# A message-passing layer: a pair's statistics one step ahead, x in three buffers, and TensorE's second layers moved between first layers

## What was changed

- The statistics of pair j + 2 are made in the step of pair j (before: pair j + 1). `rs` and `shift` have two buffers, x three, and GpSimd's `xb` (x plus bias) two.
- ScalarE normalises A at the start of a joint step, and B around the edges' hidden copies; `high_ea` comes later.
- TensorE's order in a joint step was: first layers of edges, A, B; transposes and sums of A; transposes of edges; second layers of edges and A; transposes and sums of B; second layer of B. It becomes: first layers of edges and A; second layer of edges; first layer of B; second layer of A; transposes and sums of A; transposes of edges; transposes and sums of B; second layer of B.
- VectorE does the edge results between the marks of A and B, and the results of A before A's low parts. In an edge step it inverts and normalises half a group before the results of the group before.
- GpSimd does a group's gathers in a row, then both adds for the next pair.
- At the start VectorE looks for the windows' starts before it splits weights, and prepares the first group before `dst_f` and the second weights; ScalarE runs one square root early; GpSimd does its constants before the first gathers.

The core of the diff:

```diff
@@ -102,15 +103,15 @@
         square = sb("square", [P, ST])
         spread = sb("spread", [P, ST])
         sd = sb("sd", [P, ST])
-        rs = sb("rs", [P, ST])
-        shift = sb("shift", [P, ST])
+        rs = [sb(f"rs{b}", [P, ST]) for b in range(2)]
+        shift = [sb(f"shift{b}", [P, ST]) for b in range(2)]
         hi = [sb(f"hi{r}", [P, parts[r], G], F32R) for r in range(3)]
         lo = [sb(f"lo{r}", [P, parts[r], G], F32R) for r in range(3)]
         ea_hi = [sb(f"ea_hi{b}", [P, G], F32R) for b in range(2)]
         ea_lo = [sb(f"ea_lo{b}", [P, G], F32R) for b in range(2)]
         hid = [sb(f"hid{r}", [P, C, G]) for r in range(3)]
-        xin = [None] + [[sb(f"xin{r}{b}", [P, T, D]) for b in range(2)] for r in (1, 2)]
-        xb = [None] + [sb(f"xb{r}", [P, T, D]) for r in (1, 2)]
+        xin = [None] + [[sb(f"xin{r}{b}", [P, T, D]) for b in range(3)] for r in (1, 2)]
+        xb = [None] + [[sb(f"xb{r}{b}", [P, T, D]) for b in range(2)] for r in (1, 2)]
         win = [None] + [sb(f"win{r}", [P, T, ROW]) for r in (1, 2)]
         hot = [None] + [sb(f"hot{r}", [P, T, P]) for r in (1, 2)]
         res = [None] + [sb(f"res{r}", [P, T, D]) for r in (1, 2)]
...
@@ -204,10 +205,14 @@
             return 2 * j + r - 1
 
 
+        def pair_of(n):
+            j = n - FIRST + 1
+            return j if 0 <= j < NJ else None
+
         def stats_turn(j, fast):
-            if fast or j == 0:
-                return j + FIRST
-            return EG + j - 1
+            if fast or j < 2:
+                return j + FIRST - 1
+            return EG + j - 2
 
         def blocks(r):
             return slice(0, 2 * T) if r == 0 else slice((r + 1) * T, (r + 2) * T)
...
@@ -256,9 +264,9 @@
                 sp.dma_start(ea_in[e % 2][:, :], ea_t[:, e * G:(e + 1) * G]).then_inc(ea_loaded[e % 2], 16)
 
             def load_x(r, j):
-                wait(sp, normed[r], (j - 1) * T)
-                wait(sp, xb_set[r], j - 1)
-                sp.dma_start(xin[r][j % 2][:, :, :], tile_of(x_tiles, tile_no(r, j))).then_inc(x_loaded[r][j % 2], 16)
+                wait(sp, normed[r], (j - 2) * T)
+                wait(sp, xb_set[r], j - 2)
+                sp.dma_start(xin[r][j % 3][:, :, :], tile_of(x_tiles, tile_no(r, j))).then_inc(x_loaded[r][j % 3], 16)
 
             def store_rel(e, fast):
                 sp.wait_ge(results, edge_turn(e, fast) + 1)
...
@@ -375,15 +384,15 @@
                 nc.gpsimd.tensor_copy(rel_row[b][:, :, D], dst_f[:, e * T:(e + 1) * T]).then_inc(dst_set, 1)
 
             def keep_x(r, j, fast):
-                pool.wait_ge(x_loaded[r][j % 2], 16 * (j // 2 + 1))
-                if j > 0:
-                    pool.wait_ge(results, node_turn(r, j - 1, fast) + 1)
-                nc.gpsimd.tensor_tensor(xb[r][:, :, :], xin[r][j % 2][:, :, :],
+                pool.wait_ge(x_loaded[r][j % 3], 16 * (j // 3 + 1))
+                if j > 1:
+                    pool.wait_ge(results, node_turn(r, j - 2, fast) + 1)
+                nc.gpsimd.tensor_tensor(xb[r][j % 2][:, :, :], xin[r][j % 3][:, :, :],
                                         b2[1][:, :].unsqueeze(1).to_broadcast([P, T, D]), ALU.add).then_inc(xb_set[r], 1)
 
             def low_ea(e):
-                if e == FIRST:
-                    pool.wait_ge(ea_lo_set, FIRST)
+                if e == FIRST + 1:
+                    pool.wait_ge(ea_lo_set, FIRST + 1)
                 pool.wait_ge(ea_hi_set, e + 1)
                 nc.gpsimd.tensor_tensor(ea_lo[e % 2][:, :], ea_in[e % 2][:, :], ea_hi[e % 2][:, :].bitcast(F32),
                                         ALU.subtract).then_inc(ea_lo_set, 1)
...
@@ -401,27 +410,27 @@
             pool.wait_ge(consts, 6)
             nc.gpsimd.affine_select(out=ident[:, :], in_=ident[:, :], compare_op=ALU.not_equal, fill=1.0,
                                     base=0, pattern=[[-1, P]], channel_multiplier=1).then_inc(consts, 1)
-            pool.wait_ge(idx_loaded, 32)
-            gather(0)
-            nc.gpsimd.iota(node_no[:, :], pattern=[[1, G]], base=0, channel_multiplier=0,
-                           allow_small_or_imprecise_dtypes=True).then_inc(consts, 1)
             nc.gpsimd.memset(end_row[:, :], 0.0).then_inc(end_set, 1)
             for b in range(2):
                 nc.gpsimd.memset(rel_row[b][:, :, D:ROW], 0.0).then_inc(end_set, 1)
             pool.wait_ge(end_set, 3)
             nc.gpsimd.memset(end_row[:, D:D + 1], -1.0).then_inc(end_set, 1)
+            nc.gpsimd.iota(node_no[:, :], pattern=[[1, G]], base=0, channel_multiplier=0,
+                           allow_small_or_imprecise_dtypes=True).then_inc(consts, 1)
+            pool.wait_ge(idx_loaded, 32)
+            gather(0)
             gather(1)
 
             def edge_step(e, last, fast):
                 set_dst(e)
+                if e + 2 < EG:
+                    gather(e + 2)
                 if last:
                     pool.wait_ge(loaded[1], LOADS)
                     for r in (1, 2):
                         keep_x(r, 0, fast)
-                if FIRST <= e + 1 < EG:
+                if FIRST < e + 1 < EG:
                     low_ea(e + 1)
-                if e + 2 < EG:
-                    gather(e + 2)
 
             def enter(fast):
                 pass
...
@@ -429,21 +438,17 @@
             def joint_step(e, j):
                 set_dst(e)
                 if e + 2 < EG:
-                    gather(e + 2, range(0, 2))
+                    gather(e + 2)
                 if e + 1 < EG:
                     low_ea(e + 1)
-                if j > 0:
-                    keep_x(2, j, True)
-                if e + 2 < EG:
-                    gather(e + 2, range(2, T))
                 if j + 1 < NJ:
-                    keep_x(1, j + 1, True)
+                    for r in (1, 2):
+                        keep_x(r, j + 1, True)
 
             def pair_step(j, fast):
-                if j > 0:
-                    keep_x(2, j, fast)
                 if j + 1 < NJ:
-                    keep_x(1, j + 1, fast)
+                    for r in (1, 2):
+                        keep_x(r, j + 1, fast)
 
             run(pool, edge_step, enter, joint_step, pair_step)
 
...
@@ -550,19 +555,20 @@
                     turn_nodes(r, 0)
                     (sum_window if fast else sum_windows)(r, 0)
 
-
             def joint_step(e, j):
                 turn = edge_turn(e, True)
-                for r, n in ((0, e), (1, j), (2, j)):
+                for r, n in ((0, e), (1, j)):
                     for c in range(C):
                         layer1(r, n, turn + r, c)
+                layer2(0, turn)
+                for c in range(C):
+                    layer1(2, j, turn + 2, c)
+                layer2(1, turn + 1)
                 if j + 1 < NJ:
                     turn_nodes(1, j + 1)
                     sum_window(1, j + 1)
                 if e + 1 < EG:
                     turn_edges(e + 1)
-                layer2(0, turn)
-                layer2(1, turn + 1)
                 if j + 1 < NJ:
                     turn_nodes(2, j + 1)
                     sum_window(2, j + 1)
...
@@ -632,9 +639,10 @@
             def before_node(r, j, fast):
                 return node_turn(r, j - 1, fast) if j > 0 else -1
 
+            act.wait_ge(consts, 7)
+            nc.scalar.activation(root[:, :], eps[:, :], ACT.Sqrt)
             high_ea(0, True)
-            act.wait_ge(consts, 7)
-            deviations(0, blocks(0))
+            deviations(0, 0, None)
             high_edges(0)
             act.wait_ge(loaded[0], LOADS)
 
...
@@ -645,7 +653,7 @@
                 hidden(0, turn, 0, before_edge(e, fast))
                 hidden(0, turn, 1, before_edge(e, fast))
                 if e + 1 < EG:
-                    deviations(e + 1, slice(0, ST if last else 2 * T))
+                    deviations(e + 1, e + 1, pair_of(e + 1) if e + 1 <= FIRST else None)
                     high_edges(e + 1)
                 if last:
                     normalise(1, 0, True)
...
@@ -659,20 +667,19 @@
             def joint_step(e, j):
                 turn = edge_turn(e, True)
                 more = j + 1 < NJ
+                if more:
+                    normalise(1, j + 1, True)
+                hidden(0, turn, 0, before_edge(e, True))
+                if more:
+                    normalise(2, j + 1, True, range(0, 2))
+                deviations(e + 1, some(e + 1, EG), pair_of(e + 1))
+                hidden(0, turn, 1, before_edge(e, True))
+                if more:
+                    normalise(2, j + 1, True, range(2, T))
+                hidden(1, turn + 1, 0, before_node(1, j, True))
                 if e + 1 < EG:
                     high_ea(e + 1, True)
-                hidden(0, turn, 0, before_edge(e, True))
-                if more:
-                    deviations(e + 1, slice(0 if e + 1 < EG else 2 * T, ST))
-                hidden(0, turn, 1, before_edge(e, True))
-                if more:
```

(96 more changed lines are left out.)

## The program it belongs to

```python
h = maximum(layernorm(x), 0)                      # x: 50000 nodes x 128, no scale, no shift
rel = concat([h[src], h[dst], edge_attr], -1)     # 25000 edges x 384, dst sorted
rel = relu(rel @ re_w1 + re_b1) @ re_w2 + re_b2   # hidden width 256, out 128
agg = segment_sum(rel, dst, 50000)
upd = relu(concat([h, agg], -1) @ ea_w1 + ea_b1) @ ea_w2 + ea_b2
out = x + upd
```

## Baseline

| what | value |
|---|---|
| median of three runs | 1025.0 us (1024.7 to 1025.88) |
| the profiled execution: its time, its span | 1026.14 us, 1024.3 us |
| busy: PE, PEld, DVE, ACT, POOL | 937.8 (92%), 824.5 (80%), 776.6 (76%), 555.0 (54%), 593.0 (58%) us |
| chain that ended last, by engine | PE 55%, DVE 35%, ACT 6%, issue 3%, DMA 1% |
| one joint step, from a shift of VectorE in the chain to the next | 19.76 us (497.06 to 516.82) |
| mean granted clock of TensorE | 0.992 of full speed |

### Its profile

One profiled execution on the slowest core, in us unless ns is written; L12 is line 12 of the kernel. 1 busy time (PEld: TensorE's weight loads), 2 busy tenths in 40 slices (PEclk: granted clock), 3 DMA queues, 4 the chain that ended last, 5 costly groups with the idle time before them and its releaser, 6 DMA issues.

```text
span 1024.3 us, 19955 instructions
## 1 busy us (share of the span) xinstructions
PE 937.8 (92%) x5994; PEld 824.5 (80%) x5994; DVE 776.6 (76%) x2062; ACT 555.0 (54%) x1083; POOL 593.0 (58%) x601
## 2 busy tenths in 40 slices
PE   1769999999999999999999999999999999999997
PEld 1558788788878878878887887888888788888886
DVE  5657778877877887787787788778778877877753
ACT  1235555565565556556555555655655565565554
POOL 7754656655664665666566566556646656665211
PEclk9979999999999999999999999999999999999999
DMA  5233544444453444445445444444544444454342
GB/s 167 75 83 94 154 127 128 126 153 127 125 162 120 132 132 143 128 130 159 125 125 152 128 129 128 152 125 129 161 117 131 134 143 127 130 160 125 87 126 74
DMA packets 114100, 132.51 MB, mean 129 GB/s; under 512 B 17984, under 2 KB 70080, under 8 KB 113984
## 3 DMA queue, kind: packets, MB, share of 16 engines
q1 hardware_dynamic: 101440, 105.43, 33.7%
q0 software_dynamic: 12544, 25.72, 10.1%
HBM read 92.07 MB, written 39.00 MB: 128 GB/s over the span
## 4 chain that ended last, share of the span: by engine, by line
PE 55%; DVE 35%; ACT 6%; issue 3%; DMA 1%; SPq 0%; ACTq 0%; DVEq 0%
PE l_ps L520 18%; PE l_ps L505 13%; DVE shift L746 11%; PE agg_ps L474 9%; DVE st L712 7%; DVE st L717 7%; PE l_ps L510 6%; PE edge_ps L458 4%; PE node_ps L466 4%; ACT hid L616 3%; DVE res L789 3%; DVE lo L773 3%; ACT hi L609 3%; DVE total L727 1%; DVE square L733 1%
## 5 line engine op out<-in xcount | busy, mean ns | idle before, releaser
L381 POOL TENSOR_TENSOR xb<-xin,b2n 128x512 f32<-128x512 f32 x98 | 126.4, 1291 | 295.7 <-DVE res L789 295.7
L365 POOL DMA_INDIRECT gath<-in_x,src_all x196 | 212.8, 1086 | 50.1 <-issue 32.3
L365 POOL DMA_INDIRECT gath<-in_x,dst_all x196 | 186.9, 954 | 61.3 <-issue 61.3
L624 ACT ACTIVATE h<-xin,shift,rs 128x128 f32<-128x128 f32 x392 | 170.2, 487 | 82.6 <-DVE shift L746 82.6
L505 PE MATMUL l_ps<-hi,w1n_hi 128*128 128x512 f32 x392 | 158.7, 405 | 44.5 <-ACT hid L616 44.5
L520 PE MATMUL l_ps<-w2n,hid 128*128 128x128 f32 x1568 | 191.0, 275 | 0.0
L520 PEld LDWEIGHTS l_ps<-w2n,hid 128*128 128x128 f32 x1568 | 183.0, 192 | 0.1
L768 DVE SCALAR_TENSOR_TENSOR lo<-node_ps,hi 128x512 fp32r<-128x512 f32 x98 | 67.7, 691 | 117.8 <-ACT hi L607 117.8
L616 ACT ACTIVATE hid<-l_ps,b1n 128x512 f32<-128x512 f32 x196 | 133.2, 680 | 39.1 <-PE l_ps L510 38.0
L505 PE MATMUL l_ps<-hi,w1n_lo 128*128 128x512 f32 x392 | 153.2, 391 | 0.0
L616 ACT ACTIVATE hid<-l_ps,b1e 128x512 f32<-128x512 f32 x98 | 67.6, 689 | 154.2 <-PE l_ps L510 154.2
(11 more groups left out here) (92 smaller groups left out, 1481.8 us busy)
## 6 DMA issues: line engine op xcount, KB each, us to landing
win<-rel_rows SPq DMA_DIRECT2D x392, 66.0 KB
xin<-in_x_tiles SPq DMA_DIRECT2D x98, 256.0 KB, 4.4
out<-res SPq DMA_DIRECT2D x98, 256.0 KB, 2.3
rel_rows<-rel_row SPq DMA_DIRECT2D x49, 264.0 KB, 2.1
ea_in<-in_ea_t SPq DMA_DIRECT2D x49, 256.0 KB, 3.4
gath<-in_x,src_all POOLq DMA_INDIRECT x196, 3.6
gath<-in_x,dst_all POOLq DMA_INDIRECT x196, 3.2
w1e<-in_L_gnn_re_w SPq DMA_DIRECT2D x1, 384.0 KB
```

Source lines behind the costliest of these rows:

```text
L365: nc.gpsimd.indirect_dma_start(gath[b][:, s, k, :], None, x, bass.IndirectOffsetOnAxis(ap=idx[:, e * T + k:e * T + k + 1], axis=0)).then_i ...
L381: nc.gpsimd.tensor_tensor(xb[r][:, :, :], xin[r][j % 2][:, :, :], b2[1][:, :].unsqueeze(1).to_broadcast([P, T, D]), ALU.add).then_inc(xb_s ...
L624: last = nc.scalar.activation(h[r][:, k, :], xin[r][j % 2][:, k, :], ACT.Identity, bias=shift[:, b:b + 1], scale=rs[:, b:b + 1])
```

## Timing with the edit

The kernel now needs 3.6% less time.

The kernel takes 988.36 us (987.9 to 990.02, four runs) against 1025.44 us in the same comparison: a ratio of 0.9642, with a 95% interval of 0.9625 to 0.9658. That is 37 us faster, where 48 us were forecast, and inside the forecast range.

What follows compares the result with a forecast made beforehand. The prediction took TensorE to bound the 46 joint steps, with 1.09 us idle in each. Winning 39 us there and 9 us at the start gave 1025 - 39 - 9 = 977 us, range 964 to 996.

Steps and rivals of the forecast that it cites:

- TensorE bounds the joint steps: Joint steps: TensorE busy 188.93 of 200 us, so 1.09 us idle of a 19.76 us step, waiting for ScalarE's late hidden copy.
- at most 50 us were to be won in the joint steps: 46 joint steps: removing all of TensorE's 1.09 us idle time a step gives 50 us at most.
- no work of TensorE is added: Joint steps: the change neither adds nor removes TensorE work, about 18.67 us a step, so only idle time can be won.
- the shared banks' turn-around: Between A's and B's transposes: 1.76 us left to cover about 1.35 us of copy, remainder and handovers; no margin for sums.
- the marks may wait for GpSimd's adds: VectorE in joint steps: window marks may meet GpSimd's adds and delay A's remainder; 0.25 us new wait a step estimated.
- the start gives 9 us: Start: earlier window starts, early root table and earlier edge normalisation win 9 us, limited by gathers of about 10 us a group.
- The sum: Whole kernel: 1025 - 39 (0.84 x 46, joint steps) - 9 (start) = 977 us.
- The way to a slower kernel: Joint steps: marks wait out GpSimd's adds, both banks' turn-around stands bare, 0.5 us a step worse, about 1040 us; slower 0.05.

## Review

### Why the prediction was right, and which of its terms were off

The main cause of the gain is that ScalarE no longer waits for VectorE's shift in the middle of a step, 1.87 us each time, and TensorE no longer 1.00 us for the hidden copy behind that. With the orders of TensorE and VectorE in the joint step put back, and the statistics one step ahead with ScalarE's and GpSimd's new orders and the new start kept, the kernel took 970.14 us; with TensorE's new order alone it took 1163.27 us, against 1025 us before. The step of 19.76 us became 19.11 us with the whole change, 18.73 us with the orders of TensorE and VectorE put back.

Which part of the change takes the wait away is not shown. Two things happened at once: the shift is used a step later, and it fell from 2.43 to 0.17 us because GpSimd's work no longer runs beside it. By the rows of before the shorter shift might have been enough by itself, as its 2.26 us are more than the 1.87 us that ScalarE waited for it; no run has one without the other.

- **That TensorE bounds the joint steps and idles about 1.09 us in each, for a hidden copy that stands behind a normalisation that waits for the shift.** Right as to the wait: without the new orders of TensorE and VectorE the chain has no gap on TensorE, and the step falls by 1.03 us. But it was not TensorE that bounded the steps of before. They were set by a loop through VectorE's statistics, its shift, ScalarE's copy, 12 of TensorE's 42 first-layer passes and its work up to B's sums; with longer passes that kernel lost 1.5 us, where the changed one, in which TensorE does bound the step, lost 12.7 us.
- **That at most 50 us were to be won in the joint steps.** 46 x 0.65 = 30 us were won, but the bound itself was too low. With the orders of TensorE and VectorE put back the step was 18.73 us with the longer passes in it; without these (0.26 us) it would be 18.47 us, an estimate, as no run has both. So the wait was worth some 19.76 - 18.47 = 1.29 us and not 1.09. Ends of matmuls are modelled in the profile, and the first matmuls behind the wait, 1.20 us for four where others took 0.91, counted as busy.
- **That no work of TensorE is added.** Right as to instructions, wrong as to their time, and this is the first term of the shortfall. The new 4-byte tile moved the streamed parts of h off a multiple of 64 bytes, and a first-layer pass went from about 391 to 396 ns in the records; such a tile alone, unused, did the same to the passes of the kernel before. With it and the second buffers of `rs` and `shift` allocated last and nothing else changed the kernel took 975.7 us instead of 988.36. That is 12.7 us, for which the forecast had nothing, and the largest of the terms that made it 11 us too low.
- **That transposes and sums in a row leave the shared banks' turn-around, put at 1.35 us, just covered, at 0.25 us a step with the marks.** The mechanism was right and the size too small. From the end of A's sums to the start of B's the bank takes 1.46 us, and only 1.31 us of other work (0.87 + 0.44) lie between. So 0.15 us stand bare, and the sums behind take 1.13 instead of 0.89 us, which the forecast did not have; together 0.38 us. With A's second layer back between A's banks and B's, both disappear and the kernel took 969.34 us: having them in a row costs about 19 us.
- **That the marks may wait for GpSimd's adds.** They met, but GpSimd paid: a mark that began 0.08 us before an add took its usual 0.68 us, and the add took 1.76 instead of 1.27 us. GpSimd had 4.68 us to spare in the step.
- **That the start gives 9 us.** Start and end gave about 7 us together, 5.4 us of it by the second joint step, read from the traces and not tried apart.
- **The sum.** Forecast were 0.84 us a step and 9 us, that is 48 us; it was 0.65 us a step and 7 us. The step is 1.29 (the wait) - 0.38 (the turn-around) - 0.26 (the placement) = 0.65 us shorter, where the forecast had 1.09 - 0.25. This adds up by construction, as the 1.29 us are worked out from the other two. That the time fell well inside the range is partly luck: the wait was worth 9 us more than forecast over 46 steps, which hides much of the placement's 12 us.
- **The way to a slower kernel**, a bare turn-around of both banks, did not come about. What would make the new order slow is another link: in the kernel before it meets nodes of B that are not yet normalised, idles 2.8 us, and then runs 3 us at a mean granted clock of 0.65.

With B's second layer put ahead of B's sums, to cover the bank, the kernel took 1009.36 us: the sums then end too late for VectorE, whose last low part and 3.1 us of statistics begin behind them. Here the covering work has to come from ahead of the sums of B, not from behind.

Small tiles placed last and A's second layer in between were not tried together. Which of the moved tiles lengthens a pass was not tried either: all tiles allocated behind the 4-byte one moved together, high parts, low parts and hidden layers among them, and the weights did not move.

### What to carry to other kernels

Where an in-order engine waits for statistics, making them one step ahead, with one buffer more and with the other engines' orders fitted to it, can take the wait off the path; look first at whether the awaited instruction is itself held up by its neighbour, as the shift was here. Reordering the bounding engine on top has to be judged by itself, since here it gave back 18 us. When two tiles share a PSUM bank, keep work of the bounding engine between the last write for the one and the first for the other that is longer than both copies (0.60 + 0.69 us here, 1.46 us with the handovers), and do not take that work from behind the second. After any edit that allocates something, compare the mean of an unchanged matmul before and after: here that showed, in 5 ns of 391, what moved operands cost.

### What the runs showed of the hardware that was not expected

- A matmul that streams 512 fp32r columns took 389 to 392 ns in the records (passes that do not come first in a row) where the streamed tile starts at a multiple of 64 bytes, and 394 to 399 ns at 32 bytes more; an unused tile of 4 bytes did it in one kernel, and moving three small tiles to the end undid it in the other. In the chain four passes took 0.91 and 0.94 us, 3% apart. The matmuls of the second layer, 128 columns of fp32, kept 275 ns in both places.
- A bank turn-around that did not fit cost a step more than its gap: 0.15 us bare and 0.24 us in the eight small matmuls behind it.
- Which engine paid when VectorE and GpSimd met was set by which began first: the shift, 0.16 us behind the start of GpSimd's low part, took 2.43 instead of 0.17 us, through the add that followed as well; a mark that began 0.08 us ahead of an add took its usual 0.68 us, and the add 0.49 us more than the one before it.
- An idle time of 2.8 us on TensorE, coming in every step, was followed by a granted clock of 0.65 over 3 us; a wait of 1.0 us in every step of the kernel before was not (1.00 between 400 and 600 us).
